# A graph layer whose key and value rows are gathered by two engines: row numbers as byte offsets, attribute loads from another queue, and a tile in six instead of one in eight

### Which function is being tuned?

```python
Qh = (h @ wq).reshape(n, H, DH)
Kh = (h @ wk).reshape(n, H, DH)
Vh = (h @ wv).reshape(n, H, DH)
Eh = (edge_attr @ we).reshape(-1, H, DH)
s = jnp.sum(Kh[src] * Qh[dst] * Eh, axis=-1, keepdims=True) / np.sqrt(DH)
score = jnp.exp(jnp.clip(s, -5.0, 5.0))
msg = Vh[src] * score
wV = jax.ops.segment_sum(msg, dst, num_segments=n)
Z = jax.ops.segment_sum(score, dst, num_segments=n)
h_attn = (wV / (Z + 1e-06)).reshape(n, D)
h1 = layer_norm(h + (h_attn @ wo + bo), g1, be1)
ffn = jax.nn.relu(h1 @ w1 + b1) @ w2 + b2
return layer_norm(h1 + ffn, g2, be2)
```

### Which lines change?

The row numbers for SyncE are multiplied by 512 once, by GpSimd ahead of the layers, and the table is seen as bytes, so that a number loaded to a register is the byte offset itself. Attributes are loaded from ScalarE's queue, each as soon as the projection of the group four before has been made. SyncE fetches the eighth tile of every sixth group: 32 tiles a layer where there were 24, in rounds of three passes (12 groups), with 21 or 22 rows in each group. The main loops of SyncE and VectorE are cut to three passes a trip, the counting semaphore of SyncE's rows is one for each layer and half, and TensorE waits at its start for the prelude's last staging copy.

```diff
-TILE_EVERY = 8
-SP_ROWS = P // TILE_EVERY
+TILE_EVERY = 6
+ROUND = 3
+ROUNDS = ITERS // ROUND
+SP_TILES = 2 * ROUNDS
+SP_PART = [P * c // TILE_EVERY for c in range(TILE_EVERY + 1)]
+ROW_BYTES = 2 * D * 4
...
 # fetch_rows
-                    _, rows = nc.values_load_multi_w_load_instructions(
-                        sp_all[0:1, bass.ds(k * P + c * SP_ROWS, SP_ROWS)],
...
-                    for r, row in enumerate(rows):
-                        p = c * SP_ROWS + r
-                        sp.dma_start(sp_kv[p:p + 1, tile % 2, :], kv_table[l][bass.ds(row, 1), :])\
-                            .then_inc(sp_kv_fetched[tile % 2], 16)
+                table = kv_table[l].rearrange("n c -> (n c)").bitcast(U8).unsqueeze(0)
...
+                    _, starts = nc.values_load_multi_w_load_instructions(
+                        sp_all[0:1, bass.ds(k * P + SP_PART[c], SP_PART[c + 1] - SP_PART[c])],
...
+                    for p, start in zip(range(SP_PART[c], SP_PART[c + 1]), starts):
+                        sp.dma_start(sp_kv[p:p + 1, tile % 2, :].bitcast(U8), table[:, bass.ds(start, ROW_BYTES)])\
+                            .then_inc(sp_kv_fetched[l][tile % 2], 16)
...
 # load_pass
-                    sp.wait_ge(edge_projected, done(n - RING))
-                    sp.dma_start(attr[:, s, :], attr_group(4 * i + s)).then_inc(attr_loaded[s], 16)
...
 # GpSimd, ahead of the layers
+            pool.wait_ge(indices_loaded, 64)
+            nc.gpsimd.tensor_scalar(sp_all[:], sp_all[:], float(ROW_BYTES), None, ALU.mult).then_inc(sp_bytes_ready, 1)
...
 # ScalarE
+            def load_attr(g, s, n):
+                act.wait_ge(edge_projected, done(n - RING))
+                act.dma_start(attr[:, s, :], attr_group(g)).then_inc(attr_loaded[s], 16)
...
                                 widen_onehot(s, n)
+                                load_attr(4 * i + s + RING, s, n + RING)
```

More of the change, by code:

```diff
@@ L34 @@
 BF16 = mybir.dt.bfloat16
+U8 = mybir.dt.uint8
 I32 = mybir.dt.int32
@@ L76 @@
 IDX_AHEAD = RING
-TILE_EVERY = 8
-SP_TILES = GROUPS // TILE_EVERY
-SP_ROWS = P // TILE_EVERY
-QUADS = ITERS // 4
-assert ITERS == 4 * QUADS + 1 and SP_TILES == 2 * QUADS and TILE_EVERY == 2 * RING
+TILE_EVERY = 6
[4 more added lines that the diff above has]
+ROW_BYTES = 2 * D * 4
+assert ITERS == ROUND * ROUNDS + 1 and 2 * TILE_EVERY == ROUND * RING
 PIECES = ((0, 3), (3, 6), (6, 8))
@@ L230, in gnn @@
         q_win_loaded = [sem(f"q_win_loaded{s}") for s in range(2)]
-        sp_kv_fetched = [sem(f"sp_kv_fetched{k}") for k in range(2)]
+        sp_bytes_ready = sem("sp_bytes_ready")
+        sp_kv_fetched = [[sem(f"sp_kv_fetched{l}_{k}") for k in range(2)] for l in range(L)]
         kv_gathered = [sem(f"kv_gathered{s}") for s in range(RING)]
@@ L319, in gnn, with attr_group @@
         block = ctx.enter_context(nc.Block())
+        def attr_group(g):
+            return edge_attr_t[bass.ds(g, 1)].rearrange("a h f e -> (a h f) e")
         def window_rows(table, first, w):
@@ L369, in zero_sums, with fetch_rows @@
                                  zeros[:]).then_inc(sums_zeroed[l], 16)
[L371 to L376, removed]
+            def fetch_rows(l, t, j, s, first_round, last_round):
+                ahead = RING * j + s + 1
                 tile, part = divmod(ahead, TILE_EVERY)
-                parts = (0, part) if first_quad and ahead == 1 else (part,)
-                if last_quad and tile == 2:
+                parts = (0, part) if first_round and ahead == 1 else (part,)
+                if last_round and tile == 2:
                     return
                 k = 2 * t + tile
-                if part == 0 and (tile == 2 or not first_quad):
+                table = kv_table[l].rearrange("n c -> (n c)").bitcast(U8).unsqueeze(0)
+                if part == 0 and (tile == 2 or not first_round):
                     sp.wait_ge(msg_ready, done(l * GROUPS + TILE_EVERY * (k - 2) + TILE_EVERY - 1))
@@ L385, in fetch_rows, with load_pass @@
                 for c in parts:
-                    _, rows = nc.values_load_multi_w_load_instructions(
-                        sp_all[0:1, bass.ds(k * P + c * SP_ROWS, SP_ROWS)],
-                        engines=[mybir.EngineType.SP], min_val=0, max_val=NP_ - 1,
+                    _, starts = nc.values_load_multi_w_load_instructions(
+                        sp_all[0:1, bass.ds(k * P + SP_PART[c], SP_PART[c + 1] - SP_PART[c])],
+                        engines=[mybir.EngineType.SP], min_val=0, max_val=(NP_ - 1) * ROW_BYTES,
                         skip_runtime_bounds_check_because="an edge's source is a node, so below N")
-                    for r, row in enumerate(rows):
-                        p = c * SP_ROWS + r
-                        sp.dma_start(sp_kv[p:p + 1, tile % 2, :], kv_table[l][bass.ds(row, 1), :])\
-                            .then_inc(sp_kv_fetched[tile % 2], 16)
-            def load_pass(l, t, j, first_quad=False, last_quad=False, fetch=True):
-                i = 4 * t + j
+                    for p, start in zip(range(SP_PART[c], SP_PART[c + 1]), starts):
+                        sp.dma_start(sp_kv[p:p + 1, tile % 2, :].bitcast(U8), table[:, bass.ds(start, ROW_BYTES)])\
+                            .then_inc(sp_kv_fetched[l][tile % 2], 16)
+            def load_pass(l, t, j, first_round=False, last_round=False, fetch=True):
+                i = ROUND * t + j
                 _, firsts = nc.values_load_multi_w_load_instructions(
@@ L401, in load_pass @@
                 for s in range(RING):
-                    n = l * GROUPS + 4 * i + s
-                    sp.wait_ge(edge_projected, done(n - RING))
-                    sp.dma_start(attr[:, s, :], attr_group(4 * i + s)).then_inc(attr_loaded[s], 16)
-                    sp.wait_ge(query_spread, done(n - 2))
+                    sp.wait_ge(query_spread, done(l * GROUPS + 4 * i + s - 2))
                     sp.dma_start(q_win[:, s % 2, :], q_table[l][bass.ds(firsts[s], WIN), :]).then_inc(q_win_loaded[s % 2], 16)
-                    if s == 0 and not (first_quad and j < LAG):
+                    if s == 0 and not (first_round and j < LAG):
                         load_nsum(l, i - LAG, l * GROUPS + 4 * i - 2)
                     if fetch:
-                        fetch_rows(l, t, j, s, first_quad, last_quad)
+                        fetch_rows(l, t, j, s, first_round, last_round)
             def load_nsum(l, j, written, w=PAIR):
@@ L429, in _ @@
             with sp.If(bad < 1):
+                sp.wait_ge(sp_bytes_ready, 1)
                 for l in range(L):
                     wait_tables(l)
-                    for j in range(4):
-                        load_pass(l, 0, j, first_quad=True)
+                    for j in range(ROUND):
+                        load_pass(l, 0, j, first_round=True)
                         if j == 0:
                             zero_sums(l)
-                    with sp.Fori(1, QUADS - 1) as t:
-                        for j in range(4):
+                    with sp.Fori(1, ROUNDS - 1) as t:
+                        for j in range(ROUND):
                             load_pass(l, t, j)
-                    for j in range(4):
-                        load_pass(l, QUADS - 1, j, last_quad=True)
-                    load_pass(l, QUADS, 0, fetch=False)
+                    for j in range(ROUND):
+                        load_pass(l, ROUNDS - 1, j, last_round=True)
+                    load_pass(l, ROUNDS, 0, fetch=False)
                     load_nsum(l, LAST, (l + 1) * GROUPS, QUAD)
@@ L648, in _ @@
                 turn_onehot(0, 0)
+                pe.wait_ge(c_kvq_ready, done(CHUNKS * (CH // 2) - 1))
                 for l in range(L):
@@ L829, in _ @@
                 copy_onehot_t(0, 0)
+                for s in range(RING):
+                    act.dma_start(attr[:, s, :], attr_group(s)).then_inc(attr_loaded[s], 16)
                 for l in range(L):
@@ L869, in _ @@
                 act.wait_ge(sums_written, 16 * (L * GROUPS + 1))
+                for s in range(RING):
+                    act.wait_ge(attr_loaded[s], 16 * (L * ITERS + 1))
             with act.Else():
@@ L1084, in build_carry_onehot, with of_sp @@
                                 ALU.is_equal).then_inc(carry_onehot_built, 1)
+            def of_sp(j, s):
+                return (RING * j + s) % TILE_EVERY == TILE_EVERY - 1
             def use_keys(l, t, j, s, n, last_pass):
[L1088 to L1092, removed]
+                by_sp = of_sp(j, s)
+                lost = [g % RING for g in range(TILE_EVERY - 1, 2 * TILE_EVERY, TILE_EVERY)].count(s)
+                a_round = ROUND * TILES - lost
+                short = (TILES - LAST_TILES) * int(s == RING - 1)
+                a_layer = ROUNDS * a_round + TILES - short
+                so_far = TILES * (j + 1) - sum(of_sp(before, s) for before in range(j + 1)) - short * int(last_pass)
                 mine = TILES - int(by_sp)
```

(18 more changed lines are left out.)

### What does the profiler show before the change?

One profiled execution on the slowest core, in us unless ns is written; L12 is line 12 of the kernel. 1 busy time (PEld: TensorE's weight loads), 2 busy tenths in 40 slices (PEclk: granted clock), 3 DMA queues, 4 the chain that ended last, 5 costly groups with the idle time before them and its releaser, 6 DMA issues.

```text
span 4049.7 us, 95344 instructions
## 1 busy us (share of the span) xinstructions
PE 3071.8 (76%) x21419; PEld 2910.4 (72%) x21419; DVE 2462.7 (61%) x8678; ACT 1025.3 (25%) x2034; POOL 2935.7 (72%) x3091
## 2 busy tenths in 40 slices
PE   5687878787787778877848777777877778777776
PEld 3677777776777777777838777776777777777775
DVE  6466566666656566666635665656666666656666
ACT  4222222222222222222212222222222222222222
POOL 2777777777777777777647777777777777777774
PEclk8677777777777767677657676667666676666766
DMA  5333333333333333333223333333333333333331
GB/s 169 119 93 90 92 94 90 92 90 94 90 92 89 94 90 91 92 92 92 81 89 89 91 87 87 88 90 88 87 88 89 88 87 88 88 90 88 87 88 54
DMA packets 333269, 369.97 MB, mean 91 GB/s; under 512 B 193890, under 2 KB 231907, under 8 KB 332739
## 3 DMA queue, kind: packets, MB, share of 16 engines
q0 software_dynamic: 98496, 201.92, 18.8%
q1 hardware_dynamic: 163204, 143.21, 12.4%
q10 hardware_dynamic: 71168, 21.41, 2.2%
HBM read 328.18 MB, written 38.04 MB: 90 GB/s over the span
## 4 chain that ended last, share of the span: by engine, by line
POOL 69%; issue 23%; SPq 2%; PE 2%; DVE 2%; DMA 1%; POOLq 1%; ACT 0%; ACTq 0%; DVEq 0%
POOL kv L489 69%; SPq L392 1%; DMA sums<-zeros 0%; PE acc_bank L619 0%; PE q_bank L609 0%; POOLq L487 0%; SPq L386 0%; POOLq L485 0%; DMA q_table<-kv 0%; PE e_bank L600 0%; DMA q_table<-zeros 0%; DMA kv<-kv_table,src_slot 0%; PE e_bank L638 0%; DMA nsum<-sums 0%; PE hid_bank L561 0%
## 5 line engine op out<-in xcount | busy, mean ns | idle before, releaser
L489 POOL DMA_INDIRECT kv<-kv_table,src_slot x3078 | 2931.9, 953 | 1067.2 <-issue 1066.3
L600 PE MATMUL e_bank<-we_sb,attr 128*128 128x128 f32 x3136 | 735.0, 409 | 864.5 <-DVE prod L1096 483.9
L600 PEld LDWEIGHTS e_bank<-we_sb,attr 128*128 128x128 f32 x3136 | 635.6, 300 | 917.0 <-issue 485.1
L609 PE MATMUL q_bank<-q_win,onehot_t 80*128 80x64 f32 x6272 | 977.0, 322 | 0.0
L609 PEld LDWEIGHTS q_bank<-q_win,onehot_t 80*128 80x128 f32 x6272 | 936.9, 236 | 52.6 <-issue 52.6
L1096 DVE TENSOR_TENSOR prod<-kv,e_bank 128x512 f32<-128x512 f32 (+1 forms) x392 | 266.2, 679 | 1069.3 <-DMA kv<-kv_table,src_slot 1048.7
L619 PE MATMUL acc_bank<-msg,onehot_f 128*80 128x68 f32 x6272 | 790.0, 308 | 36.1 <-ACT onehot_f L773 36.0
L619 PEld LDWEIGHTS acc_bank<-msg,onehot_f 128*80 128x80 f32 x6272 | 763.2, 223 | 36.8 <-ACT onehot_f L773 36.8
L762 ACT CAST onehot_t<-t_bank 80x1024 f32<-80x1024 bf16 x393 | 396.2, 1008 | 526.1 <-PE t_bank L593 508.5
L773 ACT CAST onehot_f<-onehot 128x640 f32<-128x640 bf16 x392 | 284.1, 725 | 468.6 <-issue 398.5
L767 ACT ACTIVATE msg<-clip 128x32 f32<-128x32 f32 x392 | 89.9, 229 | 1136.5 <-DVE clip L1115 1102.9
(11 more groups left out here) (125 smaller groups left out, 2240.0 us busy)
## 6 DMA issues: line engine op xcount, KB each, us to landing
attr<-in_edge_attr_t SPq DMA_DIRECT2D x392, 256.0 KB
sp_kv<-kv_table SPq DMA_DIRECT2D x6144, 0.5 KB
kv<-kv_table,src_slot POOLq DMA_INDIRECT x3078
sums<-carry ACTq DMA_DIRECT2D x392, 21.2 KB
q_win<-q_table SPq DMA_DIRECT2D x392, 20.0 KB
sums<-zeros SPq DMA_DIRECT2D x8, 850.0 KB, 6.9
nsum<-sums SPq DMA_DIRECT2D x94, 68.0 KB
kv_table<-kvq ACTq DMA_DIRECT2D x47, 128.0 KB
```

The source lines that it names most:

```text
L489: nc.gpsimd.indirect_dma_start(out=kv[:, s, t, :], out_offset=None, in_=kv_table[l][:, :], in_offset=bass.IndirectOffsetOnAxis(ap=src_slot ...
L600: last = pe.matmul(e_bank[:, t::TILES // 2, :], attr[:, s, t * P:(t + 1) * P], we_sb[:, l, :], start=True, stop=True)
L609: last = pe.matmul(q_bank[:, t, :], onehot_t[:, s % 2, t, :], q_win[:, s % 2, :], start=True, stop=True)
```

### How fast was the old version?

| | before |
|---|---|
| time, median of 3 (lowest, highest) | 4046.05 us (4043.48, 4049.9) |
| profiled execution: its own time, span | 4051.53 us, 4049.7 us |
| busy PE / DVE / ACT / POOL | 3071.8 / 2462.7 / 1025.3 / 2935.7 us |
| indirect gathers of GpSimd | 3078, 953 ns each |
| single-row transfers of SyncE | 6144 |
| first gather starts at | 78.93 us |
| waits of TensorE for an attribute load | 336.7 us, 125 times |
| VectorE's product with the keys waits for a gather | 1048.7 us, 354 times |

### Did it help?

Change in run time: +19.4%.

| | before | after |
|---|---|---|
| time, median (lowest, highest) | 4045.04 us (4043.48, 4049.9) | 4830.29 us (4826.21, 4832.52) |
| ratio to before, 95% interval | | 1.1938 [1.1917, 1.1958] |
| span of the profiled execution | 4049.7 us | 4827.2 us |
| busy POOL | 2935.7 us | 2918.1 us |
| idle time of GpSimd ahead of its gathers | 1067.2 us | 1836.3 us |

The account below looks back on a forecast made before the run. The prediction took GpSimd's chain of gathers to stay the bound: 16 fewer gathers at 1.25 us save 20 us, from 4046 to 4026 us. It forecast 4028 us, with 4018 to 4150 us as the range.

Parts of the forecast that it names:

- GpSimd sets the pace before, at 1.25 us a gather: Mid-layer, the chain runs through GpSimd alone, which never waits there; each gather taken from it is worth 1.25 us.
- A row must get cheaper by about 0.09 us: In SyncE's queue, 256 rows must fit into 12 groups: 141 us at the old row price, against GpSimd's 118 us.
- the ready-made offset takes away the register operation with its gap, 0.07 us: In each SyncE row, the register operation and its gap should go, 0.07 us; perhaps the move too, 0.14 us in all.
- About 22 us load the row numbers and stay: Of the 43 us of SyncE's other work, about 22 us load row numbers and were taken to stay unchanged.
- SyncE ends level with or below GpSimd's 118 us a round: Saving 0.07 us a row leaves SyncE level with or a little above GpSimd; saving 0.14 us leaves it well below.
- The prediction's own way to the slower side: Only 0.07 us a row goes, SyncE bounds at about 122 us per 12 groups, time near 4155 us; slower 0.35.
- Enough goes for GpSimd to remain the bound: SyncE's rows were taken to get cheap enough that GpSimd, at 118 us per 12 groups, stays the bound.
- the 20 us that 16 gathers are worth: Taking 8 gathers in each layer from GpSimd, 16 in all, saves 20 us if GpSimd stays the bound.
- The multiplication of the row numbers falls into GpSimd's idle time before its first gather: At the start, the multiplication was to fall into the 74 us before GpSimd's first gather.

### Why was the prediction wrong?

It forecast 4028 us, within 4018 to 4150 us, and the kernel took 4830.29 us. The main cause: SyncE fetches one tile in six row by row, and loads the tile's 128 row numbers to registers in six parts. Cutting them at 21, 42, 64, 85 and 106 makes two of three of these loads start off a multiple of 16 bytes (off the grid, for short), and such a load takes about 4.5 us where one on the grid takes about 1.6. With this cut alone replaced by 20, 40, 64, 84, 104, the changed kernel took 4034.88 us; and the kernel before, with nothing done but moving its row numbers by 20 bytes, took 4833.11 us. A round below is 12 groups.

- GpSimd sets the pace before, at 1.25 us a gather: right. The kernel before with the byte offsets and the moved attribute loads, but no more rows for SyncE, kept its time (ratio 1.0007 [0.9997, 1.0016]).
- A row must get cheaper by about 0.09 us, and the ready-made offset takes away the register operation with its gap, 0.07 us: right in kind, and a little better than said. The fused register operation of 0.037 us is gone from the trace, the move stays, and a row went from 0.403 us to 6.70 / 21 = 0.319 us, so by 0.084 us, just short of the 0.09.
- "About 22 us load the row numbers and stay": **this step failed.** It took the cost of a load to go by the count of numbers alone, from rows in which every part started 64 bytes after the last. In the changed kernel six loads in a row took 4.46 + 4.63 + 1.44 + 4.52 + 4.65 + 1.59 = 21.3 us, so the 12 of a round took about 43 us of pure load. With the row numbers padded so that every part starts on the grid, the same 12 loads take 8 x 1.59 + 4 x 1.80 = 20 us, near the forecast's 22. Those 23 us too many are nearly all of the loss: read from SyncE's timelines, from the first query load of a layer to its last, a round took on average 118.3 us before, 142.3 us after and 119.9 us padded. The 24.0 us between before and after are 785 us over the 32.7 rounds, as measured; the padded kernel's 1.6 us are about 52, where 54 were measured.
- SyncE ends level with or below GpSimd's 118 us a round: wrong because of that step; mid-layer it took 143.9 us. The prediction's own way to the slower side (a row cheaper by only 0.07 us, SyncE the bound at 122 us a round, 4155 us) had the right engine, but held the same price for the loads. The kernel with padded row numbers, in parts of 21, 21 and 22, came out as that way has it in the round, 121.6 us mid-layer, but not in the time: 4101.8 us, 1.34% slower than before. Multiplying the mid-layer excess by 32.7 overstates it, since over a whole layer the round was only 1.6 us above the 118.3 of before.
- Enough goes for GpSimd to remain the bound: in the changed kernel it doesn't, and even with the cuts at 20, 40, 64, 84 and 104 it was a tie, 118.6 us of SyncE to GpSimd's 118. Of the 20 us that 16 gathers are worth, 12 were seen in the median (ratio 0.9972 [0.9962, 0.9982]). Two things are there to take the rest, the tie, with SyncE in 38% of the chain, and the later first gather of the next point; how it divides between them wasn't run.
- The multiplication of the row numbers falls into GpSimd's idle time before its first gather, and so costs nothing: not so at the start, which came 9 us later. GpSimd was idle, but a VectorE instruction that takes 0.17 us elsewhere lasted 10.41 us beside it, and the first gather began at 87.8 us instead of 78.9. In the kernel with the byte offsets and moved attribute loads alone it began at 86.5 us, and its median is 2.6 us over before, which its interval doesn't tell from nothing; so at least part of the delay was made good later.

The Trainium skill, "Runtime: NRT & Kernel Launch", section "Instruction fetch mechanics", states "~200 ns/register even for bulk" for this instruction, which the page describes as loading registers from HBM; here it loads them from on-chip memory. The loads off the grid come to about the same (4.46 us / 21 = 0.212 us a number), the loads on the grid don't: 1.14 us for 16 is 0.071 us a number. For loads like these the measurement decides.

### What carries over to other kernels?

When a transfer or a load is cut into new pieces, a price read from the old pieces holds only if their starts lie as the old ones did: write down each new start in bytes before taking the old duration. If a queue is nearly full, as SyncE's was, price every instruction in it, the small ones too, since the kernel's time moves with their sum. A change in three parts can hold two harmless ones and one costly number: look at the split itself (here 21 against 20) before giving up the idea. The idea itself was worth little here, 12 us of 4046.

### What did the runs show of the hardware?

A load of several numbers from on-chip memory to SyncE's registers takes 1.14 us for 16, 1.37 us for 20 and about 1.60 us for 24 numbers if it starts on a multiple of 16 bytes: 0.23 us for every four. Off it by 4 or 8 bytes, 16 took 3.44 us, 21 took 4.46 us and 22 took 4.63 us, so about 0.21 us a number; 12 bytes off wasn't run. With every part's start padded to the grid, 21 took 1.59 us and 22 took 1.80 us, which is the price of 20 plus one or two times 0.21; so 22 numbers cost more than 24. All this fits a load that, from a start on the grid, fetches four numbers at a time and only what is left over one by one, and from a start off it fetches every number by itself; that reading is inferred from the durations. Some loads on the grid took 0.15 to 0.2 us less (0.98 us for 16, 1.44 us for 21), mostly the ones in a pass's first group; why stays open.

GpSimd's multiplication of 4096 numbers on a single partition took 10.55 us, that of 6144 numbers in the kernel with padded row numbers 15.73 us, and in both a VectorE instruction that takes 0.17 us otherwise lasted until it ended (10.41 and 15.57 us). In the kernel before with only the byte offsets and the moved attribute loads the multiplication of 3072 numbers took 7.96 us and the held instruction 7.71 us. The instruction held up is a tensor_scalar in all of them. The Trainium skill, "SBUF — State Buffer", section "Who interferes with whom", states a lock that fits: tensor_scalar on VectorE can enter a mode that needs the port pair shared with GpSimd, and whoever comes second "fully blocks" for the whole instruction of the other. The trace agrees, as the held instruction ended with the multiplication; it doesn't show the port itself.
